# Router tile by tile, the last LayerNorm tiles among the expert steps, and two weight pieces ahead of the first gather

### What is the reference?

```python
xn = layernorm(x)                                  # x: [4, 2048, 2048] f32
out = x + attention(xn, W_qkv, W_o) + moe(xn, gate, gate_up_proj, down_proj)

# attention: 16 heads of 128, RoPE, RMS norm of q and k, causal softmax, W_o
# moe: 32 experts, top 4 of a softmax over 32 router logits, inner width 768
router_logits = einsum('TD,DE->TE', xn, gate)
w, idx = top_k(softmax(router_logits), 4);  w = w / w.sum(-1)
g, u = split(einsum('TD,EDF->TEF', xn, gate_up_proj))
y = einsum('TEF,EFD->TED', u * silu(g), down_proj)  # weighted by w, summed over experts
```

### What was edited?

The router's logits go to one PSUM bank per tile, and VectorE picks each tile's eight largest values and their indices as soon as that tile's logits are there, in place of four rounds over all tiles. Counting and ranking use fewer VectorE instructions, and the softmax weights and the indices of the second blocks' weights are computed after the table. The first gather no longer waits for the transposes of tile 13; it waits for those of tile 8. Tiles 13, 14 and 15 are normalised and transposed between the first expert steps. Before the first gather two ring pieces are requested in place of four; the third follows the gather, the fourth and fifth follow the first two expert steps. An eighth x buffer and an eighth buffer of normalised tiles are added, and x tiles 11 to 15 are requested only when stores of normalised tiles have landed. Two small constant loads move from SyncE's queue to ScalarE's.

```diff
 NR = 5
 KEEP = 6
 NW = 4
-NX = 7
-XBUF = [0, 1, 2, 3, 4, 5, 6, 0, 1, 2, 4, 5, 6, 0, 1, 2]
-NTMP = 7
+NX = 8
+XBUF = [0, 1, 2, 3, 4, 5, 6, 7, 0, 1, 4, 5, 6, 2, 7, 0]
+NTMP = 8
+TMP = [0, 1, 2, 3, 4, 5, 6, 7, 0, 1, 2, 3, 7, 2, 3, 7]
 FAR = 1 << 20
 FAR_TOK = 1 << 18
...
 
+LATE_LN = 13
+LN_BEHIND = {("GU", 0, 0): 13, ("GU", 0, 1): 14, ("GU", 0, 2): 15}
+
+
...
     out, pos = list(att[:LEAD]), LEAD
     for i, st in enumerate(exp):
         out.append(st)
+        if st in LN_BEHIND:
+            out.append(("LN", LN_BEHIND[st], 0))
         if i in slots:
             upto = LEAD + -(-(slots.index(i) + 1) * (len(att) - LEAD) // len(slots))
...
     y4b = [at(f"y4b{i}", [P, 2 * D], F32, off) for i, off in enumerate((RING, RING + 16384, M0))]
     wend = [at(f"wend{i}", [P, 2048], BF16, RING + 32768 + i * 4096) for i in range(7)]
     xstage = [at(f"xstage{i}", [P, D], F32, off) for i, off in enumerate(
-        (M0 + 8192, M0, AT + 25600, AT, RING + 36864, RING + 45056, RING + 53248))]
+        (M0 + 8192, M0, AT + 25600, AT, RING + 36864, RING + 45056, RING + 53248, KEPT))]
     xn_tmp = [at(f"xn_tmp{i}", [P, D], BF16, off) for i, off in enumerate(
-        (M0 + 16384, M0 + 20480, WR + 8192, WR + 12288, RING + 24576, RING + 28672, RING + 32768))]
+        (M0 + 16384, M0 + 20480, WR + 8192, WR + 12288, RING + 24576, RING + 28672, RING + 32768, KEPT + 8192))]
     lnst = [at(f"lnst{i}", [P, 24], F32, C0 + i * 96) for i in range(2)]
     lnrow = [at(f"lnrow{i}", [P, 8], F32, C0 + 256 + i * 32) for i in range(4)]
     C1 = M0 + 28160
...
 
 
     def ln_evac_act(i, half):
-        return i >= NT or (half == 1 and i % 2 == 1)
-
-
-    ACT_STATS = (10, 12, 13, 14, 15)
+        if i < NT:
+            return half == 1 and i % 2 == 1
+        return i < 12
+
+
+    ACT_STATS = (10, 11, 12)
 
     def ln_mean_count(i):
         return sum(1 for j in range(i + 1) if j not in ACT_STATS)
...
         for half in range(2):
             m_read(tensor, "LN", i, half)
 
+    def logits(tb):
+        return PA[tb % 4][:, 0:32]
+
     def pe_logits(tensor, tb):
         if tb == 0:
             tensor.wait_ge(gate_in, 16)
         pe_x_ready(tensor, tb)
+        if tb >= 4:
+            tensor.wait_ge(rt_top, tb - 3)
         for k in range(KD):
-            mm = tensor.matmul(out=PA[3][:, tb * 32:(tb + 1) * 32], lhsT=xcols(k, tb * P, P),
+            mm = tensor.matmul(out=logits(tb), lhsT=xcols(k, tb * P, P),
                                rhs=gateb[:, k * 32:(k + 1) * 32],
                                start=(k == 0), stop=(k == KD - 1))
-        if tb == NT - 1:
-            mm.then_inc(rt_pe, 1)
+        mm.then_inc(rt_pe, 1)
+
 
     def pe_ranks(tensor):
         tensor.wait_ge(rt_m, 1)
-        tensor.matmul(out=PA[2][:, 0:256], lhsT=trib[:], rhs=r_m[:], start=True, stop=False)
-        tensor.matmul(out=PA[2][:, 0:256], lhsT=onesb2d[:], rhs=r_mc[:, 0:256], start=False, stop=True)
-        tensor.matmul(out=PA[2][:, 256:288], lhsT=onesb2d[:], rhs=r_mc[:, 256:288],
-                      start=True, stop=True).then_inc(rk_pe, 1)
+        tensor.matmul(out=PA[2][:, 0:288], lhsT=trib[:], rhs=r_m[:], start=True, stop=False,
+                      skip_group_check=True)
+        for n in range(1, 9):
+            mm = tensor.matmul(out=PA[2][:, 32 * n:288], lhsT=onesb2d[:], rhs=r_m[:, 0:288 - 32 * n],
+                               start=False, stop=(n == 8), skip_group_check=True)
+        mm.then_inc(rk_pe, 1)
 
 
     def pe_table(tensor, c):
...
             if i >= 1:
                 pe_logits(tensor, i - 1)
         pe_logits(tensor, NT - 1)
-        pe_v(tensor, 0, 0)
         pe_ln(tensor, 8)
-        pe_v(tensor, 0, 1)
-        pe_ln(tensor, 9)
         tensor.wait_ge(c_const, 16 * 4)
         pe_ranks(tensor)
+        pe_ln(tensor, 9)
+        pe_ln(tensor, 10)
+        pe_v(tensor, 0, 0)
+        pe_table(tensor, 0)
+        pe_table(tensor, 1)
+        pe_ln(tensor, 11)
+        pe_table(tensor, 2)
+        pe_table(tensor, 3)
+        pe_v(tensor, 0, 1)
         pe_v(tensor, 0, 2)
-        pe_ln(tensor, 10)
+        pe_ln(tensor, 12)
         pe_v(tensor, 0, 3)
-        pe_ln(tensor, 11)
-        pe_ln(tensor, 12)
-        for c in range(4):
-            pe_table(tensor, c)
-        for i in range(13, NTS):
-            pe_ln(tensor, i)
-        pe_x_ready(tensor, NTS - 2)
-        pe_x_ready(tensor, NTS - 1)
         for kind, u, v in SCHED[LEAD:]:
+            if (kind, u, v) == ("V", 0, LEAD):
+                for i in range(NT, NTS):
+                    pe_x_ready(tensor, i)
             if kind == "V":
                 pe_v(tensor, u, v)
             elif kind == "Q":
...
                 pe_av(tensor, u, NEN - 1)
             elif kind == "W":
                 pe_w(tensor, u, v)
+            elif kind == "LN":
+                pe_ln(tensor, u)
             elif kind == "TX":
                 pe_tx(tensor, u)
...
                 scalar.copy(out=x_half(half, i), in_=half_in(bank)).then_inc(m_free[bank], 1)
 
     def run_scalar(scalar):
+        scalar.dma_start(out=fconst[:], in_=fconst_d[:]).then_inc(c_fc, 16)
+        scalar.dma_start(out=identb[:], in_=constb_d[0]).then_inc(c_id, 16)
         scalar.dma_start(out=trib[:], in_=constb_d[3]).then_inc(c_const, 16)
         scalar.dma_start(out=onesb2d[:], in_=constb_d[2]).then_inc(c_const, 16)
         scalar.dma_start(out=permb[:], in_=constb_d[1]).then_inc(c_const, 16)
...
             act_ln(scalar, i)
             if i < NT:
                 scalar.wait_ge(ln_out, i + 1)
                 scalar.dma_start(out=xn_d[i * P:(i + 1) * P, :], in_=xn_tmp[tmp_of(i)][:]
                                  ).then_inc(xs_st[tmp_of(i)], 16)
-            if i >= 1 and i != NT:
+            if i >= 1:
                 act_ln_evac(scalar, i - 1)
-            if i == NT - 1:
-                act_ln_evac(scalar, i)
-            if i == NT:
+            if i == 11:
+                act_v(scalar, 0, 0)
+            if i == 12:
+                act_v(scalar, 0, 1)
+                act_v(scalar, 0, 2)
                 scalar.wait_ge(rt_sub, 1)
-                scalar.activation(out=r_w[:], in_=r_w[:], func=AF.Exp).then_inc(rt_ex, 1)
-            if 9 <= i < 9 + LEAD:
-                act_v(scalar, 0, i - 9)
-        scalar.wait_ge(ln_out, NTS)
-        scalar.dma_start(out=rope[:, 0:TSEQ], in_=rope_d[0]).then_inc(c_rope, 16)
-        scalar.dma_start(out=rope[:, TSEQ:2 * TSEQ], in_=rope_d[1]).then_inc(c_rope, 16)
-        act_ln_evac(scalar, NTS - 1)
+                scalar.activation(out=r_m4[:], in_=r_m4[:], func=AF.Exp).then_inc(rt_ex, 1)
+        act_v(scalar, 0, 3)
...
                 bank, n = MU["TX", u, 1]
                 scalar.wait_ge(m_full[bank], n + 1)
                 scalar.copy(out=xT[u % 2][:, 8 * P:16 * P], in_=PMb[bank]).then_inc(m_free[bank], 1)
+                if u == 0:
+                    act_ln(scalar, 14)
             elif kind == "GU":
                 act_gu(scalar, u, v, q)
                 q += 1
+                if (u, v) == (0, 0):
+                    act_ln(scalar, 15)
+                    scalar.wait_ge(ln_out, NTS)
+                    scalar.dma_start(out=rope[:, 0:TSEQ], in_=rope_d[0]).then_inc(c_rope, 16)
+                    scalar.dma_start(out=rope[:, TSEQ:2 * TSEQ], in_=rope_d[1]).then_inc(c_rope, 16)
             elif kind == "DN":
                 act_dn(scalar, u, v)
         for s in range(2 * NT):
...
     def outer(ap, shape):
         return ap.unsqueeze(1).to_broadcast(shape)
 
+    def route_pick(vector, tb):
+        vector.wait_ge(rt_pe, tb + 1)
+        top = r_v8[:, tb * 8:(tb + 1) * 8]
+        vector.max(out=top, in_=logits(tb))
+        vector.drain()
+        vector.max_index(out=r_i8[:, tb * 8:(tb + 1) * 8], in_max=top, in_values=logits(tb)).then_inc(rt_top, 1)
+
+
     def route_top4(vector):
+        vector.wait_ge(rt_in, 32)
+        vector.drain()
+        e4 = r_e4[:].rearrange("p (a j) -> p a j", j=4)
+        vector.tensor_copy(out=e4, in_=r_i8[:].rearrange("p (a j) -> p a j", j=8)[:, :, 0:4])
+        top = r_v8[:].rearrange("p (a j) -> p a j", j=8)
+        vector.tensor_tensor(out=r_m4[:].rearrange("p (a j) -> p a j", j=4), in0=top[:, :, 0:4],
+                             in1=top[:, :, 0:1].to_broadcast([P, 8, 4]), op=ALU.subtract).then_inc(rt_sub, 1)
+        vector.memset(r_m[:, 256:288], 0.0)
+        vector.drain()
+        s4832 = [P, 4, 8, 32]
+        vector.tensor_tensor(out=r_oh[:].rearrange("p (j a e) -> p j a e", j=4, a=8),
+                             in0=rtc[:, 0:32].unsqueeze(1).unsqueeze(1).to_broadcast(s4832),
+                             in1=r_e4[:].rearrange("p (a j) -> p j a", j=4).unsqueeze(3).to_broadcast(s4832),
+                             op=ALU.is_equal)
+        vector.drain()
+        vector.tensor_tensor(out=r_m2[:], in0=r_oh[:, 0:512], in1=r_oh[:, 512:1024], op=ALU.add)
+        vector.drain()
```

(146 more changed lines are left out.)

43 lines of the change are left out of this document (5 added, 38 removed).

### What did one profiled run look like?

How to read it: one execution, slowest core, us unless ns; L and a number is a source line. 1 busy time by engine, 2 the same in 40 slices (tenths; PEclk the granted TensorE clock), 3 DMA queues, 4 the chain that set the end, 5 groups by cost and what they waited for, 6 DMA issues and landing times.

```text
span 2474.4 us, 39734 instructions; the slowest of 8 cores (2426.7 to 2474.4 us)
## 1 busy us (share of the span) xinstructions
PE 2090.3 (84%) x12721; PEld 1203.8 (49%) x12899; DVE 941.7 (38%) x2006; ACT 993.2 (40%) x1967; POOL 548.3 (22%) x645
## 2 busy tenths in 40 slices
PE   3479889988798888989898889898988899897791
PEld 3345445644464446544564446444644465443340
DVE  6723342233314342434233422443143424342187
ACT  5823444343424453444334443444244534443000
POOL 0022212222312222222212222222222222222100
PEclk9689999999999999999999999999999999999896
DMA  9989999999999999999989999999899999999999
GB/s 289 195 153 177 178 177 182 171 184 172 176 176 166 182 172 184 174 177 171 185 160 182 177 175 177 165 179 179 167 170 181 183 179 165 177 184 212 276 279 337
DMA packets 107927, 466.63 MB, mean 189 GB/s; under 512 B 49744, under 2 KB 52432, under 8 KB 78160
## 3 DMA queue, kind: packets, MB, share of 16 engines
q0 software_dynamic: 92304, 386.20, 88.3%
q1 hardware_dynamic: 10544, 64.00, 7.9%
q10 hardware_dynamic: 4880, 13.88, 1.4%
HBM read 1371.56 MB, written 82.31 MB: 588 GB/s over the span
## 4 chain that ended last, share of the span: by engine, by line
PE 55%; DMA 26%; DVE 6%; ACT 5%; issue 4%; DVEq 2%; ACTq 1%; POOL 0%; SPq 0%; POOLq 0%
PE PM L564 19%; DMA ring<-wall 19%; PE PA L486 11%; PE PM L586 10%; PE PA L454 8%; DMA y4b<-y_scr 3%; DMA wend<-watt 2%; DMA xstage<-x_tiles 2%; PE PM L543 1%; DVE resid L1116 1%; ACT sl L697 1%; PE PA L519 1%; PE PA L504 1%; PE PA L506 1%; DMA ring<-wall,widx 1%
## 5 line engine op out<-in xcount | busy, mean ns | idle before, releaser
L564 PE MATMUL PM<-ring,xT 128*128 128x384 bf16 x4096 | 726.9, 332 | 66.6 <-DMA ring<-wall 55.4
L564 PEld LDWEIGHTS PM<-ring,xT 128*128 128x128 bf16 x4096 | 403.0, 99 | 345.9 <-issue 91.9
L586 PE MATMUL PM<-ring,hT 128*128 128x512 bf16 x1466 | 378.0, 409 | 76.2 <-DVE hT L1192 33.0
L1216 POOL DMA_INDIRECT ring<-wall,widx x192 | 197.1, 1026 | 771.3 <-PE PM L564 384.1
L486 PE MATMUL PA<-xnT,wring 128*128 128x512 bf16 x1506 | 343.9, 379 | 1.9 <-ACT q_sb L666 0.3
L695 ACT ACTIVATE sl<-gs 128x192 f32<-128x192 f32 x256 | 92.9, 363 | 588.7 <-DVE gs L1082 588.7
L586 PEld LDWEIGHTS PM<-ring,hT 128*128 128x128 bf16 x1536 | 155.2, 104 | 262.7 <-issue 123.9
L1082 DVE TENSOR_SCALAR gs<-PM 128x192 f32<-128x192 f32 x256 | 91.3, 356 | 436.3 <-PE PM L564 434.6
L1089 DVE TENSOR_TENSOR gs<-gs,sl 128x192 f32<-128x192 f32 x256 | 91.7, 358 | 418.3 <-ACT sl L699 418.3
L1210 POOL DMA_DIRECT2D ring<-wall x190 | 107.4, 565 | 625.9 <-PE PM L586 293.7
L454 PE MATMUL PA<-wring,xnT 128*128 128x256 bf16 x2048 | 238.1, 275 | 4.4 <-DMA wring<-watt 4.4
(11 more groups left out here) (151 smaller groups left out, 1975.5 us busy)
## 6 DMA issues: line engine op xcount, KB each, us to landing
ring<-wall POOLq DMA_DIRECT2D x190, 1536.0 KB, 19.0
y4b<-y_scr SPq DMA_DIRECT2D x15, 2048.0 KB, 19.4
wring<-watt POOLq DMA_DIRECT2D x56, 512.0 KB, 13.6
xstage<-x_tiles SPq DMA_DIRECT2D x16, 1024.0 KB, 25.5
resid<-x_tiles SPq DMA_DIRECT2D x1, 8192.0 KB, 52.4
out<-resid ACTq DMA_DIRECT2D x15, 512.0 KB, 18.4
xn_scr<-xn_tmp ACTq DMA_DIRECT2D x8, 512.0 KB, 19.1
wend<-watt POOLq DMA_DIRECT2D x8, 512.0 KB, 37.1
```

Source lines behind the costliest of these rows:

```text
L564: mm = tensor.matmul(out=PM[bank][:, 0:384], lhsT=xT[b % 2][:, k * P:(k + 1) * P], rhs=buf[:, k * 384:(k + 1) * 384], start=(k == 0), stop ...
L586: mm = tensor.matmul(out=PM[bank][:], lhsT=hT[:, j * P:(j + 1) * P], rhs=buf[:, j * 1024 + c * 512: j * 1024 + (c + 1) * 512], start=(j == ...
L1216: gpsimd.indirect_dma_start(out=ring[n % NR][:], out_offset=None, in_=wall_d[:], in_offset=bass.IndirectOffsetOnAxis(ap=widx[:, i * 33 + e ...
```

### What were the times without the change?

| what | value |
| --- | --- |
| times of three runs | 2650.81, 2478.66, 2670.21 us |
| the profiled execution | 2475.91 us |
| its span, slowest core (core 4) | 2474.4 us |
| spans of the eight cores | 2426.7 to 2474.4 us |
| TensorE busy, share of the span | 84% |
| VectorE, ScalarE, GpSimd busy | 38%, 40%, 22% |
| packets of the GpSimd queue, share of 16 DMA engines | 88.3% |
| waits for ring pieces, share of the chain that ended last | 19% |

### What happened to the run time?

Change in run time: -0.29%.

The changed kernel takes 2472.9 us in the median of its 23 executions, the kernel before 2478.9 us in the same comparison. The measured ratio is 0.9971, with a 95% interval of 0.9959 to 0.9983, which is 7.2 us less with an uncertainty of about 3 us. Ratios here leave out, on both sides, executions in which one half of the chip ran at a lower clock, like the two of the kernel before that took 2650.81 and 2670.21 us.

The account below looks back on a forecast made before the run. The prediction took the DMA engines, busy all the time from 175 us on, to bound the kernel. Of 14.5 us idle before, about 4 would stay, so about 10 came off 2475.9: 2466 us, range 2448 to 2484.

Parts of the forecast that it names:

- the end moves by filled idle time and not by the earlier gather: Whole kernel: weights are a fixed amount of transfer, so only filled DMA idle time, 14.5 us before, shortens it.
- the gather would go out 25 to 35 us earlier: Router to first gather, 70.8 us: fewer serial top-four rounds, weights and tile 13 waits bring the gather 25 to 35 us forward.
- the sum: Whole kernel: 14.5 us of DMA idle time less 4, about 10 us off 2475.9, giving 2466 us.
- the first hole, near 110 us: DMA idle around 110 to 126 us, put down to four landed pieces and no free ring slot.
- one hole of about 4 us would remain: Prologue: fourth and fifth pieces wait for two expert steps, leaving about 4 us idle while the gather lands.
- The way to the other side: First expert steps: TensorE waits, slots free late; one more 19 us piece latency, half the gain kept, about 2490 us.

### Why was the prediction right, with two readings that were wrong?

The main cause of the measured 7.2 us (ratio 0.9971, interval 0.9959 to 0.9983) is that DMA engines which stood idle in the prologue no longer do: 15.4 us of idle time up to 200 us before, 9.1 us after, 6.3 us less in the mean of the eight cores (one minus the DMA share, times the window). Most of it is the hole between 125 and 150 us, 8.2 us before and none after: the expert steps start 26.6 us earlier, so the buffers of the weight ring come free and are loaded again earlier. Behind it the kernel is bound by its transfers, so the rest of the earlier start is lost in waiting for them.

The prediction gave 2466 us, 10 us less than before, in a range of 2448 to 2484; 7.2 us less were measured. The range is wide enough to hold the time without any change too, so what is tested here is the argument for 10 us.

- That the end moves by filled idle time and not by the earlier gather: shown. The first gather moved by 29.7 us and the end by 7.2. One spare transfer of the size of a weight piece (1.5 MB) cost about 1 us where the engines were idle (ratios to the kernel before 1.0023 against 1.0019 without it) and about 17 us among the expert steps (1.0086). The rival, that the end follows the start of the expert steps, fails in the changed kernel with its gather put back by 15.4 us: the expert steps start 18.8 us earlier than in the kernel before, and it is still 4.7 us slower (1.0019, interval 1.0004 to 1.0034). With three weight pieces requested ahead of the first gather, a further delay of the gather from 101.6 to 117.3 us left the start of the expert steps, the time (1.0026 and 1.0019) and the idle time (20.6 and 21.1 us) where they were. The kernels side by side, means of the eight cores, time as ratio - 1 times 2478.9:

| kernel | first expert step starts, us | DMA idle against before, us | time against before, us |
| --- | --- | --- | --- |
| before | 130.2 | 0 | 0 |
| the change | 103.6 | -6.3 | -7.2 |
| fourth and fifth piece requested early as well | 104.1 | -5.4 | -10.7 |
| the change, gather 15.4 us later | 111.4 | +1.8 | +4.7 |
| three pieces ahead of a gather at 101.6 us | 129.7 | +5.2 | +6.4 |
| three pieces ahead of a gather at 117.3 us | 129.5 | +5.7 | +4.7 |

The times are uncertain by 4 to 5 us each (3 for the change). The third row's time lies 5.3 us from its idle time, a little more than that. So the table bears out the direction and the rough size, not the single microsecond.

- That the gather would go out 25 to 35 us earlier: it did, 29.7. But the step that placed it was wrong. The prediction took the gather at 129.50 us for the first one; it is the second, released by the transposes of the first block. The first goes out at 115.7 us, so the 70.8 us from the router's start to the gather were 57.0, and the gather that was expected near 97 us went out near 86, the first expert step, expected near 112, at 103.6. The chain that ended last names a transfer but not which of several; the list of GpSimd's instructions does. That the lead fell in the forecast band was partly luck, as it was taken off the wrong gather. Since the gather is not what sets the end, the sum did not suffer.

- That the first hole, near 110 us, was there because four pieces filled the ring: wrong. The fifth buffer was free from 92.5 us on, but its piece was requested only at 116.76 us, since it stood behind the gather in GpSimd's program, and the gather waited for the table. The idle time that was read off is not touched by this, but the reason tells what fills it: a gather that goes out earlier, or a request ahead of it.

- That one hole of about 4 us would remain: mis-sized. The hole between 100 and 125 us is 5.8 us in the mean of the cores, and 1.6 us more are idle between 50 and 75 us, where the kernel before has none. All kernels built on the change have that dip; the x tiles that wait for stores are the likely reason, which was not tried alone. Together that is 3.4 us more than forecast, about the 2.8 us between the forecast 10 and the measured 7.2.

- The way to the other side, TensorE starved by pieces that are requested late: between 80 and 200 us TensorE does wait for weight pieces, but 6.6 us at most at once and not the 19 us of a whole piece. And holding the pieces is not what costs. Requested early, the fourth and fifth piece filled the hole and opened one of 6.1 us behind it (mean of the cores, 125 to 150 us), because the second gather then queued behind three pieces: on one core 30.5 us from its issue to the third, against 15.6 on the slowest core of the changed kernel. Idle time stayed at 10.0 us against 9.1. Its time, 3.5 us lower than the change's, is inside the uncertainty, and no trace shows where it would come from.

- The early gather and the small number of pieces requested ahead of it belong together. With the gather put back by 15.4 us the changed kernel is slower than the kernel before (1.0019), although the router's instructions are the new ones. Which part of the 29.7 us came from the picks by tile, from the shorter counting, or from the wait for tile 13 that went was not separated.

### What carries over to other kernels?

Where a stream of weights keeps the DMA engines full for the rest of the kernel, a shorter prologue is worth about the idle time of the engines that it fills: add up one minus the DMA share over the windows ahead of the steady stretch, and forecast from that. A small transfer that everything waits for should be requested ahead of the large ones of its queue; behind three pieces of 1.5 MB the gather took 25.0 us to land, and 6.1 us in the kernel before, where the last piece had been requested 33 us ahead of it. A transfer that could go out can also be held by a wait that belongs to the instruction in front of it on the issuing engine, as the fifth piece of the kernel before was. Before a transfer's time in the chain is used, look up in the issuing engine's own list which of its kind it is.

### What did the runs show of the hardware?

How fast a gather lands goes with what its queue already holds. From the first gather's issue to the second's, about 2 us of transposes included, 8.4 us pass when only the first two pieces (1.5 MB each) were requested, over 30 us earlier; 16.9 us when they were requested 17 us earlier; and 27.5 us when three more pieces were requested 16 us before it. (In the kernel before 13.8 us pass although the first gather lands in 6.1: TensorE waits until 123.09 us for the last normalised tile and transposes that first.) The Trainium skill, in "DMA: Bandwidth & Descriptors", section "Two DMAs through the same engine are not ordered", states that within one queue of one DMA engine descriptors start in order, although they are pipelined. The traces agree: a gather that went out 15.7 us later behind the same pieces was served at the same time (128.9 against 129.1 us for what follows it).
